# Three building steps per group of a gated graph pass, a 512-column comparison, and half of the one-hots made by ScalarE

## The diff under test

Each second half group gets two building steps instead of one. The four comparisons of 128 columns in a step become one of 512. ScalarE makes the one-hots of the second half of each group as relu(1 - (r - i)^2). `apart` multiplies the window rows of all four chunks before it waits for the gathered rows. The batches of two tiles (18) instead of those of seven (63) are placed in the building stage. GpSimd may ask for windows of edges right behind the pass.

```diff
-BUILD = (1, 1)
+BUILD = (1, 2)
...
-IN_A = 7 * BATCHES
+IN_A = 2 * BATCHES
...
+            def late_one_hots(g):
+                s, b = passes[0], g % 2
+                act.wait_ge(s["rel_ready"][b], 48 * (g // 2 + 1))
+                if g > 1:
+                    act.wait_ge(s["acc_done"][b], g // 2)
+                for j in range(KU, K):
+                    done = act.activation(oh[b][:, j, :], iota_row[:, :], ACT.Square, bias=relp[b][:, j:j + 1], scale=-1.0)
+                done.then_inc(far_made, 1)
+                act.wait_ge(far_made, 2 * g + 1)
+                act.activation(oh[b][:, KU:K, :], oh[b][:, KU:K, :], ACT.Relu, bias=V[b][:, 0, C_ONE:C_ONE + 1], scale=-1.0)\
+                   .then_inc(far_made, 1)
...
                         if h == 0:
                             store_window(g)
+                            if g + 1 < NG:
+                                late_one_hots(g + 1)
...
-                pe.wait_ge(s["rows_ready"][u], 16 * KU * (g // 2 + 1))
                 for j in range(KU):
                     for part in range(3):
                         pe.matmul(psE[h][:, j, :], ohT[b][:, h * KU + j, :],
-                                  pwin[b][:, part * F:(part + 1) * F], start=(part == 0), stop=False)
-                    done = pe.matmul(psE[h][:, j, :], neg[:, :], rows[u][:, j, 0:F], start=False, stop=True)
+                                  pwin[b][:, part * F:(part + 1) * F], start=(j == 0 and part == 0), stop=False)
+                pe.wait_ge(s["rows_ready"][u], 16 * KU * (g // 2 + 1))
+                for j in range(KU):
+                    done = pe.matmul(psE[h][:, j, :], neg[:, :], rows[u][:, j, 0:F], start=False, stop=(j == KU - 1))
                 done.then_inc(s["psE_ready"][h], 1)
...
             def sum_unit(g, h):
...
+                else:
+                    pe.wait_ge(far_made, 2 * g + 2)
...
             def one_hots(g):
...
-                for j in range(K):
+                for j in range(KU):
                     done = dve.tensor_scalar(oh[b][:, j, :], iota_row[:, :], relp[b][:, j:j + 1], None, ALU.is_equal)
...
             def build_dve(at):
...
+                first = (t % 2) * HALF + st * PPS
+                dve.tensor_tensor(sel_a, iota_row[:, :].unsqueeze(1).broadcast_to([P, PPS, P]),
+                                  f[:, 0, first:first + PPS].unsqueeze(2).broadcast_to([P, PPS, P]), ALU.is_equal)
                 for q in range(PPS):
-                    e = (t % 2) * HALF + st * PPS + q
-                    dve.tensor_scalar(sel_a[:, q, :], iota_row[:, :], f[:, 0, e:e + 1], None, ALU.is_equal)
+                    e = first + q
                     done = dve.tensor_scalar(sel_k[:, q, :], iota_row[:, 0:KEYS], f[:, 1, e:e + 1], f[:, 2, e:e + 1],
                                              ALU.is_equal, ALU.mult)
```

More of the change, by code:

```diff
@@ L341, in build_program @@
         sel1 = sb("sel1", [P, PPS * (P + KEYS)])
-        early_a = [diff, sel1[:, 0:PPS * P].rearrange("p (q a) -> p q a", q=PPS)]
+        early_a = [diff[:, :, :], sel1[:, 0:PPS * P].rearrange("p (q a) -> p q a", q=PPS)]
         early_k = [flat(gated)[:, 0:PPS * KEYS].rearrange("p (q k) -> p q k", q=PPS),
@@ L430, in build_program @@
                   dict(zip(shared.split(), conv[2].values()))]
+        far_made = sem("far_made")
         hot_made, starts_made, starts_mm = sem("hot_made"), sem("starts_made"), sem("starts_mm")
@@ L603, in load_group @@
                     sp.wait_ge(s["oh_ready"][b], g // 2)
+                    sp.wait_ge(far_made, 2 * (g - 2) + 2)
                 load_rel(g)
@@ L845, in _ @@
                             ).then_inc(s["rows_ready"][u], 16)
+                while asked < DTB and STEPS * (2 * asked - 1) < S1 + STEPS // 2:
+                    window_of(asked)
+                    asked += 1
                 for b in range(2):
@@ L1101, in _ @@
                 node_rows(0)
+                late_one_hots(0)
                 for g in range(NG):
```

## The program it belongs to

```python
h = relu(layernorm(x))
# gated layer
theta = h[dst] - h[src]
w = sigmoid(relu(theta @ W1 + b1) @ W2 + b2)
agg = segment_sum(w * theta, dst, n)
indeg = segment_sum(ones, dst, n)
x = x + agg + indeg * (h @ W4 + b4)
h = relu(layernorm(x))
# two convolutions, self loops added; deg from the edge weights
def gcn(x, W, b):
    m = x @ W
    norm = dinv[s] * w * dinv[d]
    return segment_sum(m[s] * norm[:, None], d, n) + b
h = relu(layer_norm(gcn(h, W1, b1), gamma1, beta1))
h = layer_norm(gcn(h, W2, b2), gamma2, beta2)
x = x + h
```

## Baseline

| | |
|---|---|
| median of three runs | 3714.09 us (3708.1 to 3719.81) |
| profiled execution, its own time | 3698.03 us |
| its span | 3696.0 us |
| granted TensorE clock, mean | 0.932 |

### One profiled run, no edit

How to read it: one execution, slowest core, us unless ns; L and a number is a source line. 1 busy time by engine, 2 the same in 40 slices (tenths; PEclk the granted TensorE clock), 3 DMA queues, 4 the chain that set the end, 5 groups by cost and what they waited for, 6 DMA issues and landing times.

```text
span 3696.0 us, 80299 instructions
## 1 busy us (share of the span) xinstructions
PE 3047.1 (82%) x26341; PEld 2940.3 (80%) x26341; DVE 2574.7 (70%) x13043; ACT 1199.5 (32%) x3417; POOL 2361.1 (64%) x2461
## 2 busy tenths in 40 slices
PE   3566787887788878878778887988888999999998
PEld 3466677777777777777777777888888999999998
DVE  4444578888788878878788888999998333344443
ACT  3233444454445544445444543222222000000000
POOL 1577777777777777777777772444443453577775
PEclk7788899999989999999989996999999999999999
DMA  5556666777767766777667673333333777777786
GB/s 151 158 159 163 161 161 194 200 202 204 202 190 197 194 191 192 199 201 203 192 201 197 197 193 124 115 140 109 140 106 138 287 296 287 265 297 288 289 301 219
DMA packets 416392, 730.53 MB, mean 198 GB/s; under 512 B 157969, under 2 KB 295521, under 8 KB 407895
## 3 DMA queue, kind: packets, MB, share of 16 engines
q1 hardware_dynamic: 280604, 443.33, 35.3%
q0 software_dynamic: 104128, 267.61, 26.5%
q10 hardware_dynamic: 31248, 14.48, 1.4%
HBM read 566.75 MB, written 178.24 MB: 202 GB/s over the span
## 4 chain that ended last, share of the span: by engine, by line
POOL 27%; PE 22%; DVE 21%; issue 12%; DMA 11%; ACT 4%; SPq 2%; ACTq 0%; POOLq 0%; DVEq 0%
POOL rows L842 21%; PE psA L1297 11%; POOL V L862 6%; DVE rows L1768 5%; DMA rows<-table,idx 4%; DVE rows L1767 4%; DMA A<-sums 4%; DVE psE L1644 3%; PE psE L1208 2%; PE psE L1313 2%; ACT V L998 2%; DMA V<-table,relr 2%; PE psO L1269 2%; PE psE L1206 2%; DVE oh L1634 1%
## 5 line engine op out<-in xcount | busy, mean ns | idle before, releaser
L842 POOL DMA_INDIRECT rows<-table,idx x1616 | 1559.5, 965 | 513.9 <-issue 474.5
L862 POOL DMA_INDIRECT V<-table,relr x792 | 758.8, 958 | 546.7 <-PE psE L1313 272.6
L1208 PE MATMUL psE<-rows,neg 128*128 128x128 f32 x3232 | 764.3, 320 | 0.0
L1206 PE MATMUL psE<-pwin,ohT 128*128 128x128 bf16 x4848 | 568.9, 229 | 223.5 <-DMA rows<-table,idx 207.6
L1206 PEld LDWEIGHTS psE<-pwin,ohT 128*128 128x128 bf16 x4848 | 425.3, 104 | 274.4 <-issue 231.7
L1221 PE MATMUL psA<-V,oh 128*128 128x131 f32 x3232 | 481.0, 295 | 79.8 <-ACT V L998 72.9
L1208 PEld LDWEIGHTS psE<-rows,neg 128*128 128x128 f32 x3232 | 532.4, 207 | 0.0
L998 ACT ACTIVATE V<-rows,V 128x128 f32<-128x128 f32 x1616 | 516.9, 390 | 13.1
L1221 PEld LDWEIGHTS psA<-V,oh 128*128 128x128 f32 x3232 | 435.9, 207 | 90.1 <-issue 56.0
L1644 DVE SCALAR_TENSOR_TENSOR psE<-psE,v_w 128x128 f32<-128x128 f32 x1616 | 420.3, 320 | 117.5 <-PE psE L1208 116.0
L993 ACT ACTIVATE V<-z,b2col 128x4 f32<-128x4 f32 x404 | 121.7, 301 | 1004.5 <-DVE psE L1644 994.6
(11 more groups left out here) (190 smaller groups left out, 5033.3 us busy)
## 6 DMA issues: line engine op xcount, KB each, us to landing
A<-s_d SPq DMA_DIRECT2D x30, 3136.0 KB
H<-s_d SPq DMA_DIRECT2D x30, 3136.0 KB
relr<-relr_d SPq DMA_DIRECT2D x202, 256.0 KB
s_d<-A SPq DMA_DIRECT2D x57, 768.0 KB
s_d<-H SPq DMA_DIRECT2D x57, 768.0 KB
rows<-table,idx POOLq DMA_INDIRECT x1616
pwin<-pwin_d SPq DMA_DIRECT2D x202, 96.0 KB
s_d<-A SPq DMA_DIRECT2D x19, 832.0 KB
```

The lines of the kernel that those rows point to most:

```text
L842: pool.indirect_dma_start(out=rows[u][:, j, :], out_offset=None, in_=tables[0], in_offset=bass.IndirectOffsetOnAxis(ap=idx[b][:, h * KU + ...
L862: pool.indirect_dma_start(out=g_slot[u][:, j, :], out_offset=None, in_=tables[n], in_offset=bass.IndirectOffsetOnAxis(ap=e_src[tile_no % 2 ...
L1206: pe.matmul(psE[h][:, j, :], ohT[b][:, h * KU + j, :], pwin[b][:, part * F:(part + 1) * F], start=(part == 0), stop=False)
L1208: done = pe.matmul(psE[h][:, j, :], neg[:, :], rows[u][:, j, 0:F], start=False, stop=True)
```

## Measured

The kernel now needs 14.3% more time.

The changed kernel takes 4240.86 us (median of four runs, 4236.96 to 4250.25) where the one before takes 3711.1 us: a ratio of 1.1434, 95% interval 1.1413 to 1.1455. It is 14% slower. The forecast was 3515 us.

The account below looks back on a forecast made before the run. The prediction took POOL's gather issue, 10.4 us a group, to bound the pass, and VectorE the building stage behind it. It summed 3714 - 220 (behind the pass) + 35 (queueing) - 10 (window products) to about 3515 us, range 3440 to 3600.

Parts of the forecast that it names:

- the pass keeps POOL's pace but for 35 us of queueing: Gated pass: all engines stay below POOL's 10.4 us a group; tighter TensorE adds 0.2 us for 170 groups, 35 us.
- Behind the pass 420 us of building less 200 us of work moved out, net -220 us: Behind the pass: 78 steps remain of 248, 420 us less; aggregations (150 us) and batches (50 us) move there; net -220 us.
- A 512-column comparison costs 0.7 us: VectorE's building step: one 512-column comparison takes 0.7 us, so the step falls from 2.6 to about 2.1 us.
- ScalarE gains 2.7 us a group: ScalarE in the pass: four squarings near 390 ns, a long Relu and a copy add some 2.7 us a group.
- The window products ahead of the wait give 10 us back: Gated pass: issuing window products ahead of the wait for gathered rows gives perhaps 10 us back.
- The strongest way to slower: the in-order engines couple, and the pass takes 12 us a group: Pass: TensorE, waiting for ScalarE's one-hots, holds POOL's row buffers; pass grows 270 us, time near 3760 us; slower 0.05.

Follow-up runs that it names:

- the kernel with both taken back: The changed kernel with one building step in each half group again and all one-hots made by VectorE again; 3691.92 us.

## Looking back

### Why the prediction was wrong

The failed step is the sentence that the pass keeps POOL's pace but for 35 us of queueing. It was taken from busy time per group: TensorE 9.4 us, VectorE 8.2 us and ScalarE 7.7 us, each under the 10.4 us that POOL's gathers take. The pass went to 14.8 us a group and grew by 771 us, although no engine was busy more than 9.9 us of it (from 1200 to 1700 us: TensorE 9.9, VectorE 8.8, ScalarE 7.3, POOL 8.0 us a group).

**The main cause is the order of waits in the engines' queues, not work.** With all the work kept, one load moved ahead in its queue and a third selector buffer, the kernel takes 3644.46 us, 596 us less. Two rings of waits had closed, and each was opened by an experiment that takes no work away.

The first ring runs over SyncE. ScalarE makes its one-hots behind the store of the previous group's window. SyncE waits for them before it loads new edges into that group's buffers, and behind that wait in the same queue stands the load of the sums of a node tile, which VectorE needs every fourth group. The waits of SyncE in the changed kernel, 1200 to 1700 us:

```profile
SPq L605 <- ACT oh L1017: 329.5, 34, 20.8
```

In the kernel before SyncE waited in that place for gathers and, two calls on, for TensorE's difference products:

```profile
SPq L601 <- DMA rows<-table,idx: 187.4, 41, 7.2
SPq L501 <- PE psE L1208: 86.3, 46, 9.3
```

and VectorE for the sums:

```profile
DVE degs L1710 <- DMA A<-sums: 68.0, 12, 8.8
```

One such turn in the changed kernel's timeline (start us, duration us, engine, line, operation, and in brackets its idle time before):

```profile
1510.49 0.72 ACT L1017 ACTIVATE oh<-oh,V 128x512 f32<-128x512 f32 x1
...
1511.28 0.33 SPq L580 DMA_DIRECT2D relr<-relr_d  x1
...
1514.29 0.36 SPq L621 DMA_DIRECT2D A<-sums  x1
...
1518.82 0.15 DVE L1734 COPY degs<-A 128x1 f32<-128x1 f32 x1 [9.13 <-DMA A<-sums]
...
1520.28 0.30 ACT L998 ACTIVATE V<-z,b2col 128x4 f32<-128x4 f32 x1 [9.07 <-DVE psE L1668]
...
1522.16 0.95 POOL L844 DMA_INDIRECT rows<-table,idx  x1 [7.15 <-ACT V L1003]
...
1522.42 2.00 PE L1293 MATMUL psN<-gated,diff 128*128 128x98 f32 x8 [10.22 <-ACT A L1085]
```

ScalarE ends its one-hots at 1511.21 us, SyncE wakes and issues five other transfers, the sums leave at 1514.29 us and land 4.5 us later. VectorE stood for 9.13 us, so ScalarE's gating stood for 9.07 us, TensorE's building step for 10.22 us and POOL for 7.15 us. With that load issued ahead of the waits, the kernel takes 3811.63 us: 429 of the 530 us between 4240.86 and 3711.1 us. SyncE itself still waited 301.8 us of 500 for ScalarE's one-hots there: the wait stayed, and what had stood behind it was free.

The late load by itself is not the loss. The kernel before waits for it too, 68.0 us of 500, and the kernel with one step a half group and all one-hots on VectorE, which takes 3691.92 us, 71.3 us. The changed kernel's 73.1 us are as large a share, but come as 8.1 us at a time for 5.7 us before, and it cannot hide them: POOL waited 115.3 us of 500 for ScalarE where it had waited 11.5 us. Whether the kernel before would gain from the moved load as well was not tried, so how much of the 429 us the change had caused stays open.

The second ring is the steps' own. Two steps behind one another in a half group, with two selector buffers, make VectorE wait for TensorE's product before it can write the next selectors; TensorE's product waits for ScalarE's copy of an earlier step, and this stands behind a gating for which VectorE has yet to make the sums. With the sums already out of the way VectorE waited 116 us of 500 for a selector buffer. A third buffer took 167 us from the kernel, to 3644.46 us, with three steps a group and ScalarE's one-hots kept. The Trainium skill, "Perfetto Trace Analysis", section Identifying Performance Opportunities, says that a gap that repeats on the engine that should be full can mean too few buffers. Here the gap stood on VectorE, which is not the engine that sets the pace. With that difference the traces agree: its 116 us of waits for a selector buffer fell to 0.4 us of 500 with the third one.

Each cause alone costs about as much. From the kernel with both taken back (3691.92 us), ScalarE's one-hots alone bring it to 4045.77 us. The doubled step alone brings it to 4017.32 us: its pass is 518 us longer, and what is behind the pass 193 us shorter. Both bring it to 4240.86 us, 549 us where the two alone add up to 679 us. That one engine's stop hides another's would fit; it was not tried.

The other steps, one by one:

- *Behind the pass 420 us of building less 200 us of work moved out, net -220 us.* The net came true: 230 us less. Both of its terms were somewhat large. The steps' products behind the pass spanned 568 us for 248 steps (2285.9 to 2853.6 us), where 585 us had been put without a row for it, and 160 us for 78 (3069.5 to 3229.2 us): 408 us less. By difference that leaves about 178 us for the work that moved out.
- *A 512-column comparison costs 0.7 us.* It took 0.69 us.
- *ScalarE gains 2.7 us a group.* It gained 2.3 us: it was busy 247.5 us of 500, 7.3 us a group where it had been 5.0 us. The size was right enough; which queues wait for this work was left out.
- *The window products ahead of the wait give 10 us back.* Not seen. With two steps a group and all one-hots on VectorE, so that little more than this and the 512-column comparison was left of the change, the pass was 34 us longer than before. TensorE's wait for gathered rows had grown, from 39 to 59 us of 500. The longer pass goes with the comparison: the gathers that ran beside one took 1.10 us, the others 0.98 us, a cost that the forecast did not have.
- *The strongest way to slower: the in-order engines couple, and the pass takes 12 us a group.* That the engines couple and POOL's row buffers come free late is what happened, and it had been given one chance in twenty. It was mis-sized, at 12 us and 3760 us for 14.8 us and 4240.86 us, and its path was another. It had TensorE waiting for ScalarE's one-hots; TensorE did so for at most 9.5 us in the whole kernel. SyncE, an engine that computes nothing, waited for them, 329.5 us of 500, and the ring of selector buffers was not in the forecast either. SyncE's 86 us of waiting for TensorE's difference products and VectorE's 68 us of waiting for the sums stood in the trace of before.

Still open is the remainder: with the sums loaded first and a third selector buffer the kernel takes 3644.46 us, still 130 us above the forecast, and a group takes 11.5 us. The 81 us of 500 that VectorE then waits for edge data, which SyncE also loads behind ScalarE's one-hots, is the longest of its waits that are left; that this wait is what remains was read from the trace and not tried. POOL waits there 30.0 us of 500 for the indices of its gathers, which SyncE loads as well; in the three kernels without ScalarE's one-hots, the one before among them, it has no such wait.

### What to carry to other kernels

In a pipeline of in-order queues a busy share below one is no slack until each new wait has been followed through the queue that it blocks: list what stands behind it, and who waits for that. A load that is needed on time and depends on nothing new goes ahead of the waits in its queue; here two exchanged calls were worth 429 us. Whoever puts two units of a pipeline behind one another in one slot counts the buffers between the engines again; here a third one was worth 167 us.

### What the runs showed of the hardware

TensorE's clock made the waits dearer. Two stretches of the changed kernel, with the granted clock third from the end:

```profile
1520.00:1522.00 2.00, 0.00 (x0) 0.00 (x0) 1.76 (x7) 1.69 (x6) 0.00 (x0) 0.50 0.00 0
...
1500.00:1509.00 9.00, 7.39 (x72) 7.24 (x71) 5.08 (x22) 4.49 (x14) 5.71 (x6) 0.93 0.84 261
```

At the end of the 10 us in which TensorE stood for ScalarE's copy the granted clock was 0.50, the lower of its two levels (1.2 of 2.4 GHz), and the four products of a building step (eight entries in the trace) took 2.00 us; those of a step at 1505.91 us, in the stretch with a clock of 0.93, took 1.03 us. Over the pass the mean granted clock fell from 0.93 to 0.84, and with the third selector buffer it was 0.94 again. The Trainium skill, "TensorE: Matmul & The Clock Gate", section Part 1: The HAM clock gate, has the engine at 1.2 GHz when idle and at 2.4 GHz when busy, and the trace agrees. TensorE was busy only 1691 us of 2520 in the pass, slow products included. From 1200 to 1700 us it was busy 9.9 us a group, and 9.2 us in the kernel with the sums first and a third selector buffer, which does the same work at the higher clock. So an estimate from these two traces is that slow products are 0.7 of the 3.3 us a group between them, and waits the rest; how much the clock made was not measured by itself.

POOL's gathers ran longer beside VectorE's 512-column comparison. With one step in each half group and all one-hots on VectorE, the 103 gathers of 1200 to 1700 us that overlapped such a comparison took 1.10 us on average, the other 275 took 0.98 us. Over the pass the mean gather took 998 ns, and 965 ns in the kernel before, which has four 128-column comparisons in its place.
